# Local attention per 32 queries and 64 keys: scores in 64x32 parts of the array, two heads turned at once, values 64 keys deep

## The chip, the cores and the metric

The kernel runs on one core of a Trainium2 chip. The metric is the time of one execution on the device in microseconds: before the change the median of three runs is 1930.83 us (1930.39 to 1932.61). The core has five engines that run side by side and wait for each other through semaphores: TensorE (PE; its weight loads are shown as PEld), VectorE (DVE), ScalarE (ACT), GpSimd (POOL) and SyncE (SP), which issues the DMAs here.

## The reference

A short cross attention comes first, once. Then six layers run over four batches of 512 tokens with 128 channels. The part that matters here is the local attention of each layer, 16 heads of 64 channels:

```python
qkv = x @ Wqkv                        # Wqkv 128 x 3072
q = l2norm(q) * qs; k = l2norm(k) * ksc
q, k = rotary(q, scale), rotary(k, 1 / scale)
# windows of 32 queries; each sees its own 32 keys and the 32 before
sim = jnp.einsum('bhwie,bhwje->bhwij', bq, bk2) * QK_SCALE
mask = (it < jb) | (it > jb + w) | (jb == -1)
sim = jnp.where(mask, -jnp.finfo(sim.dtype).max, sim)
attn = jax.nn.softmax(sim, -1)
out = jnp.einsum('bhwij,bhwje->bhwie', attn, bv2)
...
return out @ Wo
```

A token shift stands before the attention, and a gated feed-forward part (layer norm, W1, Gelu, W2) behind it. All of it is float32.

## The kernel before

The order of the work is written out by hand. A *turn* is one layer of one batch: `it` counts 24 of them. A turn has four blocks `u` of 128 tokens, and a block four slots `s`, so that a turn has 16 slots. In each slot every engine does its part of a long pipeline; the constants `SCORE = 8`, `WEIGH = 9`, `TURN_P = 10`, `KEEP_P = 11`, `VALUES = 13` say how many slots after its projection a piece comes to that stage. Each engine executes its own list strictly in this order, so an instruction that waits holds everything behind it on its engine.

What one slot of attention does, for four pairs of heads (eight heads in two slots, `side` 0 and 1 being the first and the second head of a pair):

- TensorE, every second slot: a mask is written into the bank of the scores (L1011, two matmuls of 4 x 96 columns), and the scores are added on top (L1019). The queries are taken 64 at a time, so that each group sees KT = 96 keys: its own 64 and the 32 before. Each score matmul uses a part of 64 rows by 64 columns of the array, and four such parts lie in the array.
- VectorE: the maximum of each row over the 96 keys (L831, 4 x 96 elements a row), later the reciprocal of the sum (L910).
- ScalarE: four exponentials of 96 columns, each with the sum of its row (L682).
- GpSimd: the weights, exponentials times the inverse sum (L547). They are written at keys 32 to 127 of a tile of 128, whose first 32 columns are zero.
- TensorE: four turnings (transposes, L1063), one for each head, 128 x 128. ScalarE copies the result, 512 columns, into `probs_T` (L652, in the buffer `q_buf`).
- TensorE, every second slot: weighted values (L1037), 128 keys deep, 64 queries at a time, 16 matmuls on parts of 128 rows by 64 columns. The values of the second 64 queries lie in `v_last` as they came; those of the first 64 need the keys from 32 before the block on, and lie in `v_first`. The results fill one bank (`PS_O`, which is also the bank of the projection of v), and ScalarE copies them to `attn_T` (L706).

The values are copied from PSUM by ScalarE into `v_last` (L694), and SP then moves two parts of them to other partitions with two DMAs for each half of the heads (L407, L411, `spread_values`). In block 2 the same SP queue issues, behind them, the two DMAs of the next turn's shifted tokens (L417, L418), which ScalarE rounds at the start of block 3 (L636). On the first turn of four in each layer it loads the output projection's weights and on the second the feed-forward weights. `wait_ge` stands for a wait, and `after` for one that is left out where the value is zero or less.

Around this stand, on TensorE, the projections of q, k and v (L1089, three passes each), the turnings of the rotated q and k (L1079), the output projection (L1104, sixteen passes in slots (2,2) and (2,3)) and the feed-forward matmuls (L1150, L1127).

## Time and profile before

| | |
|---|---|
| median of three runs | 1930.83 us |
| the profiled execution | 1929.74 us, of which the span is 1928.0 us |
| busy | TensorE 1716.6 us (89%), VectorE 1555.1 (81%), ScalarE 1557.9 (81%), GpSimd 1021.7 (53%) |
| mean granted TensorE clock | 0.986 |
| DMA | 66.90 MB, 56087 packets, q1 13.9% of 16 engines |
| largest waits | GpSimd for ScalarE's seed 408.8 us, GpSimd for the inverse sum 333.0 us |

The span runs from the first to the last instruction. Busy times are shares of it; matmuls are pipelined and overlap, so a pass's duration is longer than the distance to the next one, and the distance is its price. Idle time on an engine that is not the bound (GpSimd here) costs nothing.

### The profile page before, as it was taken

The page shows a single profiled execution, that of the slowest core. Times are in us where ns is not written, and L with a number is a line of the kernel's source. Part 1 is how long each engine was busy: PE and PEld are TensorE (multiplying, and loading weights), DVE is VectorE, ACT ScalarE, POOL GpSimd, SP SyncE. Part 2 cuts the span into 40 slices and gives each one's busy share as a digit, 9 for nine tenths or more (in the row PEclk, how much of TensorE's full clock was granted, in tenths as well). Part 3 has the DMA queues.
Part 4 walks back from the last instruction along what each step waited for, and adds up shares of the span by engine and source line. Part 5 has one row for each costly group of instructions (what it writes and reads, how often), then busy time and mean ns, then how long its engine had stood idle before and what let it go on. Part 6 is the DMA issues. An engine that isn't in the chain of part 4 may idle for free.

```text
span 1928.0 us, 54925 instructions
## 1 busy us (share of the span) xinstructions
PE 1716.6 (89%) x18564; PEld 1198.5 (62%) x18564; DVE 1555.1 (81%) x3369; ACT 1557.9 (81%) x5312; POOL 1021.7 (53%) x1838
## 2 busy tenths in 40 slices
PE   2589999899899899999998998998999999989986
PEld 2466666666666666666666666666666666666653
DVE  6698887887888778878878878887788788788863
ACT  3388978978879889789789788898897897897872
POOL 1176555556556456455555565564565555555530
PEclk9699999999999999999999999999999999999998
DMA  3011111111111111111111211111111111111110
GB/s 102 22 37 32 33 34 28 35 47 39 30 36 29 29 39 45 37 28 30 36 28 45 47 28 30 36 27 42 39 35 36 28 22 39 38 27 27 23 22 22
DMA packets 56087, 66.90 MB, mean 35 GB/s; under 512 B 15431, under 2 KB 34501, under 8 KB 55813
## 3 DMA queue, kind: packets, MB, share of 16 engines
q1 hardware_dynamic: 55812, 63.40, 13.9%
q8 instruction: 154, 2.52, 0.6%
q14 instruction: 121, 0.98, 0.2%
HBM read 18.41 MB, written 1.05 MB: 10 GB/s over the span
## 4 chain that ended last, share of the span: by engine, by line
PE 41%; DVE 25%; ACT 18%; issue 14%; POOL 1%; SPq 0%; DMA 0%; ACTq 0%; DVEq 0%; POOLq 0%
PE ps L1104 9%; ACT exps L682 8%; PE ps L1089 8%; PE ps L1019 5%; DVE sin_part L843 4%; DVE neg_max L831 4%; DVE ps L864 4%; PE ps L1063 3%; PE ps L1127 3%; PE ps L1079 3%; PE ps L1037 3%; PE ps L1011 2%; DVE norm L850 2%; ACT gate_sb L657 2%; ACT q_buf L652 2%
## 5 line engine op out<-in xcount | busy, mean ns | idle before, releaser
L682 ACT ACTIVATE exps<-ps,neg_max 128x96 f32<-128x96 f32 x1536 | 509.2, 357 | 120.9 <-DVE neg_max L831 120.9
L547 POOL TENSOR_TENSOR probs<-exps,inv_sum 128x384 f32<-128x384 f32 x384 | 318.7, 830 | 334.1 <-DVE inv_sum L910 333.0
L571 POOL TENSOR_TENSOR rotated<-rotated,twice_inv_norm 128x512 f32<-128x512 f32 x384 | 401.1, 1045 | 28.4 <-POOL twice_inv_norm L533 0.9
L682 ACT ACTIVATION_READ_ACCUMULATOR exps<-ps,neg_max 128x1 f32 x1536 | 338.8, 221 | 0.0
L843 DVE TENSOR_TENSOR sin_part<-ps,rot 128x256 f32<-128x256 f32 x768 | 286.4, 415 | 9.0 <-ACT squares L713 9.0
L831 DVE TENSOR_REDUCE neg_max<-ps 128x4 f32<-128x384 f32 x384 | 208.8, 544 | 95.7 <-PE ps L1019 95.0
L1089 PE MATMUL ps<-wqkv_high,shifted_low 128*128 128x512 f32 x576 | 268.4, 466 | 11.9 <-DVE rotated L879 6.8
L879 DVE TENSOR_TENSOR rotated<-ps,sin_part 128x512 f32<-128x512 f32 x384 | 264.8, 690 | 14.3 <-PE ps L1079 4.3
L1079 PEld LDWEIGHTS ps<-const,rotated 128*128 128x128 f32 x1536 | 185.0, 141 | 130.2 <-issue 127.5
L864 DVE TENSOR_TENSOR ps<-ps,rot 128x512 f32<-128x512 f32 x384 | 264.6, 689 | 0.5 <-issue 0.5
L850 DVE TENSOR_REDUCE norm<-squares 128x8 f32<-128x512 f32 x384 | 259.5, 676 | 0.0
L521 POOL TENSOR_TENSOR correction<-seed 128x16 f32<-128x16 f32 x192 | 41.7, 217 | 408.8 <-ACT seed L717 408.8
L713 ACT ACTIVATE squares<-ps 128x512 f32<-128x512 f32 x384 | 246.0, 641 | 6.4 <-PE ps L1089 6.4
L1063 PE MATMUL ps<-const,probs 128*128 128x128 f32 x1536 | 230.9, 273 | 14.3 <-ACT q_buf L652 12.4
L652 ACT COPY q_buf<-ps 128x512 f32<-128x512 f32 x384 | 240.2, 626 | 0.8 <-PE ps L1063 0.8
L1079 PE MATMUL ps<-const,rotated 128*128 128x128 f32 x1536 | 232.2, 274 | 1.4 <-POOL rotated L571 1.4
L1063 PEld LDWEIGHTS ps<-const,probs 128*128 128x128 f32 x1536 | 186.8, 140 | 74.4 <-POOL probs L547 20.7
L1089 PE MATMUL ps<-wqkv_low,shifted_high 128*128 128x512 f32 x576 | 228.8, 397 | 0.0
L1089 PE MATMUL ps<-wqkv_high,shifted_high 128*128 128x512 f32 x576 | 228.4, 397 | 0.0
L674 ACT COPY k_T<-ps 128x512 f32<-128x512 f32 x192 | 120.6, 628 | 102.8 <-PE ps L1079 102.6
L1037 PE MATMUL ps<-q_buf,v_first 128*64 128x64 f32 x3072 | 131.6, 227 | 53.7 <-issue 53.0
L1104 PE MATMUL ps<-attn_T,wo_sb 128*128 128x512 f32 x384 | 175.3, 599 | 2.1 <-ACT attn_T L706 0.9
(163 smaller groups left out, 3043.6 us busy)
## 6 DMA issues: line engine op xcount, KB each, us to landing
v_first<-v_last SPq DMA_DIRECT2D x192, 128.0 KB, 2.2
v_first<-v_last SPq DMA_DIRECT2D x190, 64.0 KB, 2.1
wqkv_raw<-in_L_ffn_Wqkv_dram SPq DMA_DIRECT2D x48, 192.0 KB, 2.5
wo_sb<-in_L_ffn_Wo_dram SPq DMA_DIRECT2D x6, 512.0 KB, 5.1
shifted<-stream SPq DMA_DIRECT2D x24, 128.0 KB, 2.4
shifted<-stream SPq DMA_DIRECT2D x24, 127.8 KB, 2.3
w_sb<-in_L_ffn_W_dram SPq DMA_DIRECT2D x6, 341.0 KB
out_dram<-x_tok SPq DMA_DIRECT2D x4, 256.0 KB, 2.5
```

The source lines that it names most:

```text
L547: pool.tensor_tensor(probs[:, g, :, WINDOW:P], exps[:, g % 2, :, :], inv_sum[:, g % 2, :].rearrange("p (j k) -> p j k", k=1) .to_broadcast ...
L571: pool.tensor_tensor(rotated[:, cs, :].rearrange("p (h d) -> p h d", h=8), rotated[:, cs, :].rearrange("p (h d) -> p h d", h=8), twice_inv ...
L652: act.copy(probs_T[:, (s - KEEP_P) % 4, :, :], ps[:, PS_PT, :].rearrange("p (j q) -> p j q", j=4)).then_inc(pT_kept, 1)
L682: last = act.activation(exps[:, s % 2, j, :], ps[:, scores_bank(s), j * KT:(j + 1) * KT], ACT.Exp, bias=neg_max[:, s % 2, j:j + 1], accum_ ...
L831: dve.tensor_reduce(neg_max[:, s % 2, :], scores, AX, ALU.max, negate=True).then_inc(neg_max_ready, 1)
L843: last = dve.tensor_tensor(swapped[:, :, h, :], halves[:, :, 1 - h, :], part.to_broadcast([P, 8, HALF]), ALU.mult)
L850: dve.tensor_reduce(norm2[:, cs, :, 0], squares[:, cs % 2, :].rearrange("p (h d) -> p h d", h=8), AX, ALU.add).then_inc(norm2_ready, 1)
L864: dve.tensor_tensor(bank.rearrange("p (h d) -> p h d", h=8), bank.rearrange("p (h d) -> p h d", h=8), rot_table(ct, 0 if cs < 2 else 2, cu ...
L1063: last = nc.tensor.transpose(ps[:, PS_PT, P * j:P * (j + 1)], probs[:, (s - TURN_P) % SLOTS, j, :], ident)
L1079: last = nc.tensor.transpose(ps[:, PS_QKT, P * j:P * (j + 1)], rotated[:, s, P * j:P * (j + 1)], ident)
L1089: last = nc.tensor.matmul(out, x_part[:, u, tokens], w, start=(n == 0), stop=(n == 2))
L1104: last = nc.tensor.matmul(bank, wo_sb[:, j, :], attn_T[:, j, :], start=(j == 0), stop=(j == PAIRS - 1))
```

## The change

Everything in the attention now goes by windows of 32 queries and 64 keys: `KT` is 64 instead of 96.

- The scores of one pair of heads are eight matmuls (four windows, two heads) on parts of 64 rows by 32 columns, with 64 moving columns; there were four, on parts of 64 by 64 with 96 moving columns.
- Mask, maximum, exponentials and weights work on 4 x 64 instead of 4 x 96 elements a row.
- The weights of two pairs of heads lie side by side in 128 columns, so that one turning takes two: two turnings a slot instead of four, and a copy of 256 columns instead of 512. The zeroed columns are gone.
- The weighted values are 64 keys deep, on parts of 64 by 64: pairs with even numbers stand in rows 0 to 63, odd ones in rows 64 to 127. There are 32 matmuls of 32 columns instead of 16 of 64. The results of odd pairs go to the right half of the bank of the even scores, those of even pairs to the right half of `PS_O`; one copy of ScalarE takes both.
- Each window needs its own 64 keys of values at the right partitions. One window of four has them in place for each parity (`v_tokens`); three are moved (`v_moved`), by eight DMAs a half instead of two, in pieces of 128 columns.
- Two waits are new: the mask and scores wait for the copy of the values output of the slot before (`o_kept`), and the values wait for the exponentials of the even scores, since each pair of stages now shares a bank.
- The banks 2 and 3 are exchanged. `chunk_kept` writes an old wait in another form.

```diff
 BLOCKS = TOKENS // P
 SLOTS = 4
 PAIRS = HEADS // 2
-QT = 64
-KT = QT + WINDOW
+WINDOWS = P // WINDOW
+KT = 2 * WINDOW
...
-        probs_T = q_buf[:, 2 * PAIRS * P:].rearrange("p (a j q) -> p a j q", a=4, j=4)
+        probs_T = q_buf[:, 2 * PAIRS * P:3 * PAIRS * P].rearrange("p (a j q) -> p a j q", a=4, j=2)
...
-        v_first = sb("v_first", [P, 2, INNER])
-        v_last = sb("v_last", [P, 2, INNER])
+        v_tokens = sb("v_tokens", [P, 2, INNER])
+        v_moved = sb("v_moved", [P, 2, 3, INNER // 2])
...
-        probs = sb("probs", [P, 4, 4, P])
+        probs = sb("probs", [P, 4, 4, KT])
...
-        PS_V = PS_O = 2
-        PS_QKT, PS_S, PS_PT, PS_S_ODD, PS_FF = 3, 4, 5, 6, 7
+        PS_V = PS_O = 3
+        PS_QKT, PS_S, PS_PT, PS_S_ODD, PS_FF = 2, 4, 5, 6, 7
...
-                cols = slice(512 * half, 512 * half + 512)
-                sp.wait_ge(v_last_kept, 2 * b + half + 1)
-                sp.dma_start(v_first[QT:P, parity, cols], v_last[0:QT, parity, cols]
-                             ).then_inc(v_first_kept[half][parity], 16)
+                sp.wait_ge(v_kept, 2 * b + half + 1)
+                for even in (True, False):
+                    for place, window in enumerate((0, 2, 3) if even else (0, 1, 2)):
+                        low = 0 if even else KT
+                        source, into = (0, WINDOW) if window == 0 else (WINDOW * (window - 1), 0)
+                        rows = KT - into
+                        sp.dma_start(moved_pairs(low + into, rows, parity, place, half),
+                                     token_pairs(source, rows, parity, half, even)
+                                     ).then_inc(v_windows_kept[half][parity], 16)
                 if first:
                     return
-                sp.dma_start(v_first[WINDOW:QT, parity, cols], v_last[P - WINDOW:P, 1 - parity, cols]
-                             ).then_inc(v_before_kept[half][1 - parity], 16)
+                for even in (True, False):
+                    sp.dma_start(moved_pairs(0 if even else KT, WINDOW, parity, 0, half),
+                                 token_pairs(P - WINDOW, WINDOW, 1 - parity, half, even)
+                                 ).then_inc(v_before_kept[half][1 - parity], 16)
...
                     after(pool, pT_ready, G - 3)
-                    pool.tensor_tensor(probs[:, g, :, WINDOW:P], exps[:, g % 2, :, :],
+                    pool.tensor_tensor(probs[:, g, :, :], exps[:, g % 2, :, :],
...
                     act.copy(probs_T[:, (s - KEEP_P) % 4, :, :],
-                             ps[:, PS_PT, :].rearrange("p (j q) -> p j q", j=4)).then_inc(pT_kept, 1)
+                             ps[:, PS_PT, 0:2 * P].rearrange("p (j q) -> p j q", j=2)).then_inc(pT_kept, 1)
...
-                    act.copy(attn_T[:, 4 * half:4 * half + 4, P * block:P * (block + 1)],
-                             ps[:, PS_O, :].rearrange("p (j q) -> p j q", j=4)).then_inc(o_kept, 1)
+                    act.copy(attn_T[:, 4 * half:4 * half + 4, P * block:P * (block + 1)]
+                             .rearrange("p (j x) q -> p x j q", x=2),
+                             ps[:, PS_O:PS_S + 1, 2 * P:4 * P].rearrange("p x (j q) -> p x j q", j=2)).then_inc(o_kept, 1)
...
                     after(pe, exp_ready, K - SCORE)
+                    after(pe, o_kept, duos(it, u, s, VALUES - 1))
...
-                        for side, second in ((0, 0), (1, 1), (0, 1), (1, 0)):
-                            head = slice(side * DHEAD, (side + 1) * DHEAD)
-                            t0 = P * gu + QT * second
-                            last = nc.tensor.matmul(ps[second * QT:(second + 1) * QT, scores_bank(side), j * KT:(j + 1) * KT],
-                                                    q_T[head, gu % 2, pair, QT * second:QT * (second + 1)],
-                                                    k_T[head, pair, t0:t0 + KT], start=False, stop=(j == 3),
-                                                    skip_group_check=True)
+                        for window in range(WINDOWS):
+                            t0 = P * gu + WINDOW * window
+                            for side in range(2):
+                                head = slice(side * DHEAD, (side + 1) * DHEAD)
+                                last = nc.tensor.matmul(ps[window * WINDOW:(window + 1) * WINDOW, scores_bank(side),
+                                                           j * KT:(j + 1) * KT],
+                                                        q_T[head, gu % 2, pair, WINDOW * window:WINDOW * (window + 1)],
+                                                        k_T[head, pair, t0:t0 + KT], start=False, stop=(j == 3),
+                                                        skip_group_check=True)
                     last.then_inc(s_ready, 1)
                 if s % DUO and in_body(nominal, u, s, VALUES):
                     back = (s - VALUES) // SLOTS
                     block, half = (u + back) % BLOCKS, (s - VALUES) % SLOTS // DUO
                     pe.wait_ge(pT_kept, K - VALUES + 2)
                     after(pe, o_kept, duos(it, u, s, VALUES))
-                    after(pe, v_last_kept, values_before(it, u, s))
-                    pe.wait_ge(v_first_kept[half][block % 2], moved(it, u + back))
-                    after(pe, v_before_kept[half][(block - 1) % 2], moved(it, u + back - 1))
-                    for second in range(2):
-                        values = (v_last if second else v_first)[:, block % 2, :]
-                        for j in range(4):
-                            for side in range(2):
-                                at = P * (4 * half + j) + DHEAD * side
+                    after(pe, v_kept, values_before(it, u, s))
+                    pe.wait_ge(v_windows_kept[half][block % 2], 6 * moved(it, u + back))
+                    after(pe, v_before_kept[half][(block - 1) % 2], 2 * moved(it, u + back - 1))
+                    pe.wait_ge(exp_ready, min(K - SCORE, PER_TURN * TURNS))
+                    for window in range(WINDOWS):
+                        for j in (0, 2):
+                            for odd, side in ((0, 0), (1, 1), (0, 1), (1, 0)):
+                                pair = 4 * half + j + odd
+                                keys = slice(odd * KT, (odd + 1) * KT)
+                                if window == (3 if odd else 1):
+                                    at = P * pair + DHEAD * side
+                                    values = v_tokens[keys, block % 2, at:at + DHEAD]
+                                else:
+                                    place = (0, 1, 2)[window] if odd else (0, 0, 1, 2)[window]
+                                    at = P * (pair // 2) + DHEAD * side
+                                    values = v_moved[keys, block % 2, place, at:at + DHEAD]
+                                at = 2 * P + P * (j // 2) + WINDOW * window
                                 last = nc.tensor.matmul(
-                                    ps[side * DHEAD:(side + 1) * DHEAD, PS_O, P * j + QT * second:P * j + QT * (second + 1)],
-                                    values[:, at:at + DHEAD],
-                                    probs_T[:, (s - VALUES + side) % 4, j, second * QT:(second + 1) * QT],
-                                    start=(second == 0 and j == 0), stop=(second == 1 and j == 3), skip_group_check=True)
+                                    ps[side * DHEAD:(side + 1) * DHEAD, PS_S if odd else PS_O, at:at + WINDOW], values,
+                                    probs_T[keys, (s - VALUES + side) % 4, j // 2, WINDOW * window:WINDOW * (window + 1)],
...
                     after(pe, pT_kept, G)
-                    for j in range(4):
-                        last = nc.tensor.transpose(ps[:, PS_PT, P * j:P * (j + 1)], probs[:, (s - TURN_P) % SLOTS, j, :],
-                                                   ident)
+                    for j in range(2):
+                        last = nc.tensor.transpose(ps[:, PS_PT, P * j:P * (j + 1)],
+                                                   probs[:, (s - TURN_P) % SLOTS, 2 * j:2 * j + 2, :]
+                                                   .rearrange("p j k -> p (j k)"), ident)
```

The instructions as they stand on TensorE, from a mask to the next values stage (the shape is that of the result; `q_buf` holds both the queries and the turned weights). Before:

```order
L1011 MATMUL ps<-band_bf,ident_bf 128x384 [waits exp_ready,k_ready,q_ready]
L1011 MATMUL ps<-band_bf,ident_bf 128x384
L1019 MATMUL ps<-k_T,q_buf 64x96 x16
L1089 MATMUL ps<-wqkv_high,shifted_low 128x512 [waits shifted_ready,summed_ready,wqkv_low_ready,wqkv_high_ready]
...
L1089 MATMUL ps<-wqkv_high,shifted_low 128x512 [waits o_kept,v_last_kept]
...
L1063 MATMUL ps<-const,probs 128x128 [waits pT_kept,probs_ready]
L1063 MATMUL ps<-const,probs 128x128 x3
...
L1037 MATMUL ps<-q_buf,v_first 64x64 [waits v_first_1_0_kept,v_last_kept,v_before_1_1_kept,o_kept,pT_kept]
L1037 MATMUL ps<-q_buf,v_first 64x64 x7
L1037 MATMUL ps<-q_buf,v_last 64x64 x8
```

The same place after the change:

```order
L1029 MATMUL ps<-band_bf,ident_bf 128x256 [waits exp_ready,o_kept,k_ready,q_ready]
L1029 MATMUL ps<-band_bf,ident_bf 128x256
L1038 MATMUL ps<-k_T,q_buf 32x64 x32
L1121 MATMUL ps<-wqkv_high,shifted_low 128x512 [waits shifted_ready,summed_ready,wqkv_low_ready,wqkv_high_ready]
...
L1121 MATMUL ps<-wqkv_high,shifted_low 128x512 [waits o_kept,v_kept]
...
L1091 MATMUL ps<-const,probs 128x128 [waits pT_kept,probs_ready]
L1091 MATMUL ps<-const,probs 128x128
...
L1066 MATMUL ps<-q_buf,v_moved 64x32 [waits v_windows_0_0_kept,v_before_0_1_kept,v_kept,exp_ready,o_kept,pT_kept]
L1066 MATMUL ps<-q_buf,v_moved 64x32 x7
L1066 MATMUL ps<-q_buf,v_tokens 64x32
L1066 MATMUL ps<-q_buf,v_moved 64x32
L1066 MATMUL ps<-q_buf,v_tokens 64x32
```

The 16 score matmuls became 32, the 16 of the values 32, the turnings two instead of four; the mask's wait has `o_kept` in addition, which before stood only at the projection of v some matmuls later, and the values' wait has `exp_ready`. One of four windows reads `v_tokens`, in alternation with `v_moved`.

On SP's queue, in block 2, around the shifted tokens. Before:

```order
L407 DMA v_first<-v_last 64x512
L411 DMA v_first<-v_last 32x512
L407 DMA v_first<-v_last 64x512
L411 DMA v_first<-v_last 32x512
L417 DMA shifted<-stream 64x512
L418 DMA shifted<-stream 64x511
```

After:

```order
L411 DMA v_moved<-v_tokens 32x2x128
L411 DMA v_moved<-v_tokens 64x2x128 x2
L411 DMA v_moved<-v_tokens 32x2x128
L411 DMA v_moved<-v_tokens 64x2x128 x2
L417 DMA v_moved<-v_tokens 32x2x128 x2
L434 DMA shifted<-stream 64x512
L435 DMA shifted<-stream 64x511
```

Two DMAs stood between the wait for the copy of v and the shifted tokens; now eight do.

## Rows read from the trace of the kernel before

**Rows 1.** The page: busy time, share of the span and instructions of each engine.
```profile
PE 1716.6 (89%) x18564; PEld 1198.5 (62%) x18564; DVE 1555.1 (81%) x3369; ACT 1557.9 (81%) x5312; POOL 1021.7 (53%) x1838
```

**Rows 2.** The page: the chain that ended last, shares of the span.
```profile
PE 41%; DVE 25%; ACT 18%; issue 14%; POOL 1%; SPq 0%; DMA 0%; ACTq 0%; DVEq 0%; POOLq 0%
PE ps L1104 9%; ACT exps L682 8%; PE ps L1089 8%; PE ps L1019 5%; DVE sin_part L843 4%; DVE neg_max L831 4%; DVE ps L864 4%; PE ps L1063 3%; PE ps L1127 3%; PE ps L1079 3%; PE ps L1037 3%; PE ps L1011 2%; DVE norm L850 2%; ACT gate_sb L657 2%; ACT q_buf L652 2%
```

**Rows 3.** Windows of one turn: length, busy us by engine, clock, DMA.
```profile
979.35:988.00 8.65, 8.19 (x120) 6.48 (x113) 8.00 (x19) 8.31 (x31) 6.32 (x13) 1.00 0.11 27
988.00:1012.00 24.00, 23.95 (x213) 15.57 (x212) 16.40 (x37) 15.78 (x60) 13.69 (x23) 1.00 0.13 29
1012.00:1035.00 23.00, 19.96 (x239) 14.49 (x237) 21.48 (x48) 20.74 (x76) 12.15 (x25) 1.00 0.26 68
1035.00:1054.39 19.39, 17.54 (x210) 12.06 (x212) 16.36 (x36) 18.90 (x58) 10.28 (x19) 1.00 0.10 22
```

**Rows 4.** Chain of waits in time, two slots: start, us, engine, line, passes.
```profile
1046.27 0.48 PE ps L1011 x2
1046.75 0.82 PE ps L1019 x32
...
1049.17 0.44 PE ps L1063 x4
...
1050.90 1.08 PE ps L1037 x32
```

**Rows 5.** Timeline of TensorE: start, us, line; eight passes of the output projection.
```profile
1004.38 3.70 PE L1104 MATMUL ps<-attn_T,wo_sb 128*128 128x512 f32 x8
```

**Rows 6.** Windows, L1019 alone: x counts passes, then weight loads, touching each.
```profile
1026.57:1026.60 0.03, 0.02 (x4) 0.03 (x4) 1.00 0.00 0
1026.60:1026.70 0.10, 0.10 (x4) 0.10 (x8) 1.00 0.00 0
1026.70:1026.74 0.04, 0.04 (x8) 0.04 (x12) 1.00 0.00 0
```

**Rows 7.** Groups by line: busy us, mean ns, idle before and its releaser.
```profile
L682 ACT ACTIVATE exps<-ps,neg_max 128x96 f32<-128x96 f32 x1536 | 509.2, 357 | 120.9 <-DVE neg_max L831 120.9
...
L850 DVE TENSOR_REDUCE norm<-squares 128x8 f32<-128x512 f32 x384 | 259.5, 676 | 0.0
...
L652 ACT COPY q_buf<-ps 128x512 f32<-128x512 f32 x384 | 240.2, 626 | 0.8 <-PE ps L1063 0.8
...
L831 DVE TENSOR_REDUCE neg_max<-ps 128x4 f32<-128x384 f32 x384 | 208.8, 544 | 95.7 <-PE ps L1019 95.0
...
L1104 PE MATMUL ps<-attn_T,wo_sb 128*128 128x512 f32 x384 | 175.3, 599 | 2.1 <-ACT attn_T L706 0.9
...
L636 ACT CAST shifted_high<-shifted 128x128 fp32r<-128x128 f32 x96 | 32.9, 344 | 8.1 <-DMA shifted<-stream 8.0
```

**Rows 8.** Waits of the whole span: us in total, times, longest us.
```profile
PE ps L1011 <- ACT exps L682: 36.7, 75, 0.7
...
ACT shifted_high L636 <- DMA shifted<-stream: 8.0, 6, 2.0
```

**Rows 9.** Timeline of SP's queue: start, duration of the issue, line.
```profile
1148.69 0.46 SPq L407 DMA_DIRECT2D v_first<-v_last  x1
1149.20 0.59 SPq L411 DMA_DIRECT2D v_first<-v_last  x1
...
1150.47 0.60 SPq L418 DMA_DIRECT2D shifted<-stream  x1
```

**Rows 10.** Timeline of ScalarE: start, us, line, idle before in brackets.
```profile
1154.29 0.65 ACT L713 ACTIVATE squares<-ps 128x512 f32<-128x512 f32 x1
1154.78 0.34 ACT L636 CAST shifted_high<-shifted 128x128 fp32r<-128x128 f32 x1
...
1158.66 0.59 ACT L674 COPY k_T<-ps 128x512 f32<-128x512 f32 x1 [3.06 <-PE ps L1079]
```

More of the change, by code:

```diff
@@ L414, in shift_tokens, with token_pairs, moved_pairs @@
+            def token_pairs(row, rows, parity, half, even):
+                cols = v_tokens[row:row + rows, parity, 512 * half:512 * half + 512]
+                pairs = cols.rearrange("p (a x c) -> p a x c", x=2, c=P)
+                return pairs[:, :, 0, :] if even else pairs[:, :, 1, :]
+            def moved_pairs(row, rows, parity, place, half):
+                return v_moved[row:row + rows, parity, place, 256 * half:256 * half + 256].rearrange("p (a c) -> p a c", c=P)
             def shift_tokens(b):
@@ L1042, in slot @@
+                                    probs_T[keys, (s - VALUES + side) % 4, j // 2, WINDOW * window:WINDOW * (window + 1)],
+                                    start=(window == 0 and j == 0), stop=(window == 3 and j == 2), skip_group_check=True)
                     last.then_inc(o_ready, 1)
@@ L1072, in slot @@
                     pe.wait_ge(rotated_ready, c + 1)
[L1074 to L1077 removed]
+                    chunk_kept(pe, it, u, s)
                     for j in range(4):
```

35 lines of the change are left out of this document (17 added, 18 removed).

## The prediction

> **What bounds the kernel now.** I read the engine table first, then the chain of waits, then the windows of one turn, and only then single lines. In the engine table [rows 1] the reader is to see three engines close together: TensorE 89% of the span, VectorE and ScalarE 81% each, GpSimd 53%. No engine alone explains the time. The chain [rows 2] says the same: 41% TensorE, 25% VectorE, 18% ScalarE, 14% issue, spread over fifteen lines. One turn (a layer of one batch, 16 slots) lasts 75.04 us, and 24 of them make 1801 us of the 1928.0 us span. Its four windows [rows 3] are the important view. From 988 to 1012 TensorE is busy 23.95 of 24.00 us (the output projection lies there): TensorE bounds these 5 slots. From 1012 to 1035 VectorE has 21.48 and ScalarE 20.74 of 23.00 us, TensorE only 19.96: VectorE bounds 5 slots. From 1035 to 1054.39 ScalarE has 18.90 of 19.39 us: it bounds 4 slots (the Gelu and its table loads). In the first window, 2 slots, all three stand at 8.00 to 8.31 of 8.65 us. So the bound changes hands within a turn, and a saving counts only where its own engine is full.
>
> **TensorE, pass by pass.** A float32 matmul appears in the trace as two passes. The prices of now: the two mask matmuls 0.48 us, 32 score passes 0.82 us, four turnings 0.44 us, 32 value passes 1.08 us [rows 4]. What a pass costs when it has the array alone is read from the output projection: eight passes of 512 columns in 3.70 us, of which 0.60 is the last one's own duration, so 3.10/7 = 0.443 us for one, or 0.86 ns a column [rows 5, 7]. By that price 96 columns take 83 ns and 64 columns 55 ns. The small parts do work side by side: four score passes are in flight within 1026.57 to 1026.60, no fifth joins until after 1026.70, and then four more join in 0.04 us [rows 6]. Eight such groups of four at 83 ns are 0.66 us, and 0.16 us is left of the 0.82 for the first weights and the last pass. The value parts are 128x64, so two passes run at a time: sixteen groups in 1.08 - 0.16 = 0.92 us, 57 ns each, where 64 columns cost 55.
>
> Scores after: 32 matmuls are 64 passes of 64 columns, over eight parts of 64x32. Eight at a time gives eight groups of 55 ns, 0.44 us, and four starts were seen in 0.04 us [rows 6], so eight need about 0.06 us and the group is as long as its starts: 8 x 0.06 + 0.16 = 0.64 us. I take 0.65, a gain of 0.17 us. Bounds: if only four run at a time, 16 x 0.055 + 0.16 = 1.04 us, a loss of 0.22; if what is paid is the measured mean of a pass, 0.82/32 = 25.6 ns, 64 passes are 1.64 us, a loss of 0.82. Values after: 64 passes of 32 columns with 64 columns of weights, over four parts. Their columns would take 27 ns, but today no part takes new weights faster than every 57 ns, so I let the weights set the group: 16 x 0.055 = 0.88 against 0.92, a gain of 0.04 us. Bounds: 16 x 0.027 = 0.43 if weights hide behind the other parts (gain 0.5), and 16 x (0.055 + 0.027) = 1.31 if they don't overlap at all (loss 0.38). The mask matmuls go from 384 to 256 columns: a third of 0.48 us is 0.16 at most; a part of it is not columns, I take 0.11. Two turnings instead of four in each slot: 0.22 us a slot, 0.44 a pair of slots. A pair of slots has one score stage and one value stage, so TensorE gains 0.17 + 0.04 + 0.11 + 0.44 = 0.76 us a pair.
>
> The Trainium skill speaks against this change: "TensorEngine Tiling (Array Packing)", Performance Considerations, gives each matmul an overhead of about 60 cycles, so that one column costs as much as sixty, and warns against tiling a side that is already small. By that page 64 score passes would be 64 x 25 ns = 1.6 us, not 0.65. The trace stands nearer to another page, "TensorE: Matmul & The Clock Gate", Part 3, which has passes on different parts of the array start some 4 ns apart: here four started within 0.03 us [rows 6]. The first rule stays as a rival below.
>
> **The other engines.** The slope of ScalarE over columns is (626 - 344)/384 = 0.73 ns, from a copy of 512 and a cast of 128 columns [rows 7]. Each exponential loses 32 columns, 23 ns, four in a slot 0.09 us; the copy of the turned weights loses 256 columns, 0.19 us. Together 0.28 us a slot. On VectorE the maximum reads 128 columns less at (676 - 544)/128 = 1.03 ns: 0.13 us a slot [rows 7]. GpSimd weighs 256 instead of 384 columns; it is busy 53% and gains nothing that counts. The new joint copy of the values output reads two banks with the same 512 columns; I cost it at nothing.
>
> **Sum, in two ways.** By windows of the turn, each with the engine that is full in it: 2 slots x 0.13 (the smallest of the three gains) + 2.5 pairs x 0.76 + 5 slots x 0.13 + 4 slots x 0.28 = 0.26 + 1.90 + 0.65 + 1.12 = 3.93 us, times 24 = 94 us. By the chain [rows 2], shares of 1928.0 us: exponentials 8% x 23/357 = 10; neg_max 4% x 132/544 = 19; scores 5% x 0.17/0.82 = 20; turnings L1063 3% x 1/2 = 29; values 3% x 0.04/1.08 = 2; masks 2% x 0.11/0.48 = 9; copy L652 2% x 188/626 = 12: 101 us. I take 97 us.
>
> **What the change adds.** First, a wait. The odd half of the values output now lies in the bank of the even scores, so the mask matmuls wait not only for the exponentials of the slot before but for the values copy behind them on ScalarE. Today 75 of 192 mask stages stand waiting for the exponentials, 36.7 us in all [rows 8]; there the copy comes 0.5 us later (an instruction of 512 columns holds ScalarE 0.49 us, 1154.29 to 1154.78 [rows 10]). Behind the masks stand the scores, and for these waits VectorE's maximum: 75 x 0.5 = 37 us. It could be nothing, where the queues shift so that TensorE arrives later anyway, or 192 x 0.5 = 96 us. The value stage's new wait for the exponentials adds nothing: it already waits for the copy of v, which stands behind the same exponentials.
>
> Second, the queue of SP. A half of the values is now moved by eight DMAs instead of two. One issue holds SP 0.46 to 0.60 us, and the first two start 0.51 us apart [rows 9]; six more are 3.1 to 3.6 us for each half. The moved values are needed about seven slots later, so they are hidden. But in block 2 the two transfers of shifted tokens stand behind them in the same queue; the second was issued at 1150.47 [rows 9], and ScalarE rounds them at 1154.78 [rows 10]. Now they land some 3.4 us later. ScalarE then has nothing to do for 3.06 us before L674 anyway [rows 10], and some slack before that, so an ordinary turn pays nothing. In the 6 turns that also load the feed-forward weights the tokens were already late (8.0 us in 6 waits [rows 8]); there twelve more issues come ahead, 6.6 us, of which 3 are covered: up to 4 us x 5, of which I take 10 us.
>
> 97 - 37 - 10 = 50 us. The profiled execution took 1929.74 us (span 1928.0), 1.1 us under the median of 1930.83, so the forecast is 1880 us.
>
> **Rivals.**
> 1. A pass costs a fixed time, not columns: 64 score passes 1.64 us, 64 value passes at the same price 1.64 us (1.08 now). A pair of slots then costs TensorE 0.82 + 0.56 - 0.55 = 0.83 us more, 6.6 us a turn. TensorE's 69.64 busy us of the turn's 75.04 [rows 3] become 76.2, and half of its 5.4 us of waiting stays: 78.9 us, +3.9 x 24 = +93, about 2023 us. For it: the mean of a pass is 25.6 ns today, and 192 x 64 = 12,288 more passes hang on it. Against it: groups of four that start together [rows 6]. It decides the sign from a mean of roughly 17 ns a score pass on: 64 x 17 = 1.09 us, 0.44 over my 0.65, and 5% x 0.44/0.82 = 52 us of the chain. This is the case on the other side.
> 2. Only four parts run at a time, since each neighbour in the order differs from the last in the row alone, not in the column: scores 1.04 instead of 0.65 us. In the chain that is 5% x 0.39/0.82 = 46 us: 1926 us, hardly a change.
> 3. The new wait at the masks takes everything: 96 instead of 37 us: 1939 us, slightly slower. Against it: in the TensorE window [rows 3] the exponentials are done long before.
> 4. The values are bound by neither weights nor starts (0.5 us gained a pair, part of it on the chain, 3% x 0.46/1.08 = 25 us) and the new wait costs half, 18 us less: 1837 us.
>
> **How the numbers follow.** Chances: the forecast and its near surroundings (1850 to 1905) 0.46, rival 1 0.19, rival 2 0.13, rival 3 0.10, rival 4 0.12. About 0.2% (4 us) is what a measurement of this kernel can tell from no change. Faster: 0.46, 0.12, and 0.08 of rival 2, 0.66. Same: 0.04 of rival 2 and 0.03 of rival 3, 0.07. Slower: the rest of these two and rival 1, 0.27. The range of 8 in 10 goes from 1825 (rival 4 with some more) to 1985 (the lighter part of rival 1). Those of faster cases alone would be 1835 to 1910.
>
> **What would show it.** Scores: from the first score pass to the next projection 0.65 us, eight starts before the first group ends; 1.0 is rival 2, 1.6 is rival 1. Values: the stage near 1.1 us. TensorE's busy time in the first TensorE window lower by some 2 us in 24. The wait of the mask matmuls no longer for the exponentials but for the attn_T copy, in more than 75 places. ScalarE's wait for the shifted tokens above 8.0 us, but under 25. The prediction is wrong if the score stage is longer than now, or if ScalarE or TensorE waits for the moved values at all.

## The result and the profile after

| | before | after |
|---|---|---|
| median | 1931.72 us (1930.06 to 1934.32, 6 runs) | 1920.07 us (1917.85 to 1925.52, 6 runs) |
| ratio | | 0.9943, 95% interval 0.9925 to 0.9961 |
| profiled execution | 1929.74 us, span 1928.0, clock 0.986 | 1917.85 us, span 1916.0, clock 0.969 |
| DMA packets | 56087 | 203419 |

The kernel is 11.7 us faster, and some 51 us were forecast. The time lies in the forecast range, the sign is right, and the size is wrong by 40 us. The page of after, engines and chain, to be laid beside [rows 1, 2]:

```profile
PE 1645.8 (86%) x30084; PEld 1133.8 (59%) x30084; DVE 1508.1 (79%) x3369; ACT 1436.5 (75%) x5312; POOL 940.2 (49%) x1837
...
PE 38%; DVE 22%; ACT 20%; issue 12%; SPq 6%; DMA 1%; POOL 1%; ACTq 0%; DVEq 0%; POOLq 0%
```

Every engine has less to do: TensorE 71 us less, VectorE 47, ScalarE 121, GpSimd 82. The span is only 12 us shorter. What is new in the chain is "SPq 6%": the queue of SP, absent before, now sets part of the end. The groups by line, against [rows 7]:

```profile
L698 ACT ACTIVATE exps<-ps,neg_max 128x64 f32<-128x64 f32 x1536 | 464.3, 323 | 159.5 <-DVE neg_max L848 156.3
...
L848 DVE TENSOR_REDUCE neg_max<-ps 128x4 f32<-128x256 f32 x384 | 157.9, 411 | 115.3 <-PE ps L1038 113.8
L668 ACT COPY q_buf<-ps 128x256 f32<-128x256 f32 x384 | 153.8, 400 | 0.8 <-PE ps L1091 0.8
```

The exponentials went from 357 to 323 ns, the maximum from 544 to 411, the copy of the turned weights from 626 to 400. The slopes of the forecast gave 334, 412 and 438: right within a tenth. The stages of TensorE, in the chain of waits (start, us, line, passes), to be laid beside [rows 4]:

```profile
1040.16 0.79 PE ps L1038 x53
...
1042.54 0.22 PE ps L1091 x2
...
1044.05 1.06 PE ps L1066 x64
```

The scores (L1038, 64 passes, of which this chain counts 53) cost 0.79 us for 0.82, the turnings (L1091) 0.22 for 0.44 a slot, the values (L1066) 1.06 for 1.08. The next score stage is slower, by the same view:

```profile
1047.04 0.86 PE ps L1038 x54
```

From its first pass to the next projection a score stage takes 0.79 us in the median of all 192 stages, but about a quarter of them take 0.84 or more, and the mean is 0.82, that of before. Neither of the rivals in which small passes are dear has come true. But the waits of the whole span have changed, against [rows 8]:

```profile
ACT exps L698 <- DVE neg_max L848: 156.3, 192, 1.9
DVE neg_max L848 <- PE ps L1038: 113.8, 106, 4.2
ACT shifted_high L652 <- DMA shifted<-stream: 108.3, 24, 10.8
PE ps L1029 <- ACT attn_T L722: 92.5, 114, 1.9
PE ps L1066 <- ACT exps L698: 16.9, 21, 1.6
```

The masks (L1029) wait for the copy of the values output 114 times, 92.5 us. They waited 75 times, 36.7 us, for the exponentials. ScalarE waits 108.3 us for the shifted tokens, where it was 8.0. The values (L1066) wait for the exponentials in 21 places, 16.9 us, where they never did. Nobody waits for the moved values themselves. The last view shows where in the program the time is. It has whole turns, from the first mask of one to that of the next (length, busy us of TensorE, its weight loads, VectorE, ScalarE and GpSimd, clock). First one turn of before:

```profile
985.67:1060.73 75.06, 69.66 (x767) 48.62 (x767) 62.24 (x137) 63.75 (x221) 42.45 (x77) 1.00 0.16 38
```

and of after an ordinary turn and two of the turns that load the feed-forward weights:

```profile
980.72:1053.60 72.88, 65.64 (x1247) 45.22 (x1248) 60.26 (x138) 58.74 (x221) 39.09 (x77) 1.00 0.25 63
...
1053.60:1132.30 78.70, 67.86 (x1247) 46.78 (x1248) 60.32 (x138) 58.65 (x221) 39.09 (x77) 0.96 0.24 57
...
457.24:537.08 79.84, 70.94 (x1246) 48.67 (x1247) 60.53 (x138) 59.05 (x221) 39.18 (x78) 0.91 0.23 57
```

All turns of before but the first two last 75.03 to 75.07 us. Of after, most others last 72.8 to 73.3 (a few 74.0), 2.1 less. The five that load weights last 79.8, 77.6, 78.7, 77.3 and 76.5, on average 78.0: 2.9 us *more* than before. The first turn went from 57.4 to 61.1. So the change gains 2.1 us in an ordinary turn, and six turns are longer than they were.

What happens there stands in the timeline of SP's queue of after, to be laid beside [rows 9] (start, duration, line):

```profile
1057.16 3.95 SPq L411 DMA_DIRECT2D v_moved<-v_tokens  x6
1061.15 1.99 SPq L417 DMA_DIRECT2D v_moved<-v_tokens  x2
1063.19 0.59 SPq L392 DMA_DIRECT2D w_sb<-in_L_ffn_W_dram  x1
...
1073.26 4.91 SPq L411 DMA_DIRECT2D v_moved<-v_tokens  x6
1078.21 1.28 SPq L417 DMA_DIRECT2D v_moved<-v_tokens  x2
1079.54 0.59 SPq L434 DMA_DIRECT2D shifted<-stream  x1
1080.17 0.60 SPq L435 DMA_DIRECT2D shifted<-stream  x1
```

The weights' loads hold the queue from 1063.19 to 1073.22. Behind them stand eight moves of values (1073.26 to 1079.49), and only then the two loads of tokens. The same turn of before has the loads of weights for nearly as long (9.0 us), but two short moves behind them:

```profile
1067.46 0.33 SPq L392 DMA_DIRECT2D w_sb<-in_L_ffn_W_dram  x1
...
1076.50 0.47 SPq L407 DMA_DIRECT2D v_first<-v_last  x1
1077.01 0.59 SPq L411 DMA_DIRECT2D v_first<-v_last  x1
1077.65 0.60 SPq L417 DMA_DIRECT2D shifted<-stream  x1
```

ScalarE in after meanwhile (start, us, line, idle before in brackets):

```profile
1071.22 0.64 ACT L730 ACTIVATE squares<-ps 128x512 f32<-128x512 f32 x1
...
1082.62 0.30 ACT L652 CAST shifted_high<-shifted 128x128 fp32r<-128x128 f32 x1 [10.76 <-DMA shifted<-stream]
```

It stands for 10.76 us, as its next instruction needs tokens that are issued behind everything else. TensorE then runs dry, and its clock falls (same columns as the turns):

```profile
1074.00:1078.00 4.00, 4.00 (x79) 2.66 (x77) 2.72 (x7) 0.00 (x0) 0.37 (x1) 1.00 0.29 69
1078.00:1082.00 4.00, 0.22 (x1) 0.00 (x0) 2.75 (x7) 0.00 (x0) 1.25 (x2) 0.90 0.42 97
1082.00:1086.00 4.00, 2.67 (x7) 1.56 (x8) 0.27 (x1) 3.38 (x15) 0.00 (x0) 0.50 0.01 3
```

From 1078 to 1082 TensorE is busy 0.22 us. Directly behind that its granted clock is 0.50, the lower of the two levels (1.2 and 2.4 GHz), so the first work of the resumed turn is slow as well.

### The profile page after: what moved, and what is told of

Same layout as the page of the kernel before. It is cut to its first block, busy times and chain, and to the rows that moved or that the text cites. A ratio compares the mean times of both kernels' runs of the same rounds, so it can differ in the third digit from the quotient of the medians.

```text
span 1916.0 us, 79494 instructions
## 1 busy us (share of the span) xinstructions
PE 1645.8 (86%) x30084; PEld 1133.8 (59%) x30084; DVE 1508.1 (79%) x3369; ACT 1436.5 (75%) x5312; POOL 940.2 (49%) x1837
## 2 busy tenths in 40 slices
DMA packets 203419, 106.27 MB, mean 55 GB/s; under 512 B 33830, under 2 KB 200100, under 8 KB 203044
## 3 DMA queue, kind: packets, MB, share of 16 engines
q14 instruction: 129, 1.06, 0.2%
## 4 chain that ended last, share of the span: by engine, by line
PE 38%; DVE 22%; ACT 20%; issue 12%; SPq 6%; DMA 1%; POOL 1%; ACTq 0%; DVEq 0%; POOLq 0%
ACT exps L698 9%; PE ps L1121 8%; PE ps L1136 7%; PE ps L1038 6%; DVE sin_part L860 3%; PE ps L1066 3%; ACT attn_T L722 3%; PE ps L1159 3%; DVE neg_max L848 3%; PE ps L1105 3%; DVE ps L881 3%; PE ps L1029 2%; SPq L411 2%; DVE norm L867 2%; PE ps L1182 2%
## 5 line engine op out<-in xcount | busy, mean ns | idle before, releaser
L698 ACT ACTIVATE exps<-ps,neg_max 128x64 f32<-128x64 f32 x1536 | 464.3, 323 | 159.5 <-DVE neg_max L848 156.3
L563 POOL TENSOR_TENSOR probs<-exps,inv_sum 128x256 f32<-128x256 f32 x384 | 236.1, 615 | 369.1 <-DVE inv_sum L927 360.5
L698 ACT ACTIVATION_READ_ACCUMULATOR exps<-ps,neg_max 128x1 f32 x1536 | 328.5, 214 | 0.0
L1066 PE MATMUL ps<-q_buf,v_moved 64*64 64x32 f32 x9216 | 219.7, 222 | 35.2 <-issue 17.4
L848 DVE TENSOR_REDUCE neg_max<-ps 128x4 f32<-128x256 f32 x384 | 157.9, 411 | 115.3 <-PE ps L1038 113.8
L730 ACT ACTIVATE squares<-ps 128x512 f32<-128x512 f32 x384 | 242.1, 630 | 7.2 <-PE ps L1121 7.2
L1066 PEld LDWEIGHTS ps<-q_buf,v_moved 64*64 64x64 f32 x9216 | 201.1, 136 | 74.4 <-issue 73.9
L1091 PE MATMUL ps<-const,probs 128*128 128x128 f32 x768 | 150.2, 278 | 31.2 <-ACT q_buf L668 30.3
L1182 PE MATMUL ps<-ff_in,w_sb 128*114 128x512 f32 (+1 forms) x288 | 151.4, 611 | 27.9 <-DVE gate_sb L958 24.7
L1038 PE MATMUL ps<-k_T,q_buf 64*32 64x64 f32 x12288 | 169.7, 224 | 0.0
```

Source lines behind the costliest of these rows:

```text
L698: last = act.activation(exps[:, s % 2, j, :], ps[:, scores_bank(s), j * KT:(j + 1) * KT], ACT.Exp, bias=neg_max[:, s % 2, j:j + 1], accum_ ...
L730: act.activation(squares[:, s % 2, :], ps[:, s % 2, :], ACT.Square).then_inc(squares_ready, 1)
L1038: last = nc.tensor.matmul(ps[window * WINDOW:(window + 1) * WINDOW, scores_bank(side), j * KT:(j + 1) * KT], q_T[head, gu % 2, pair, WINDO ...
L1066: last = nc.tensor.matmul(ps[side * DHEAD:(side + 1) * DHEAD, PS_S if odd else PS_O, at:at + WINDOW], values, probs_T[keys, (s - VALUES + ...
```

## The experiments

Three causes were in question: the queue of SP (tokens late behind more DMAs; Q in the expectations), the new wait of the masks for `o_kept` (W), and, for the score stage that cost 0.79 us and not 0.65, how fast TensorE is supplied with passes (S). The first four kernels shared one chip and runs of the kernel before with a median of 1933.72 us, the last four another chip and 1931.87. Times are compared as they stand; where two kernels ran on different chips, their distance is uncertain by some 2 us more.

### Tokens first in the queue

```diff
+                        if (u, s) == (2, 2) and nominal + 1 < TURNS:
+                            sp.wait_ge(shifted_ready, BLOCKS * (it + 1))
+                            shift_tokens((i + 1) % BATCHES)
                         ago, half = v_chunk(nominal, u, s)
                         if half is not None:
                             spread_values(BLOCKS * it + u - ago, half, ...)
-                        if (u, s) == (2, 2) and nominal + 1 < TURNS:
-                            ...
```

> The changed kernel with one thing other: in block 2 SP issues the two transfers of shifted tokens ahead of the eight that move values. Theory Q (the queue of SP took the gain): ScalarE's 2.6 to 3.9 us in front of L652 in an ordinary turn go, the turns that load feed-forward weights keep most of theirs (their stall is 8.7 to 10.8 us, of which 5 go). Time 1920 less 5 x 4 and up to 18 x 0.8, so 1890 to 1905 us. Rival C (that wait is covered by ScalarE's wait for TensorE behind the output projection): the ordinary turn stays at 73.0 us, only the feed-forward turns shorten, 1900 to 1910 us. Rival W (the mask's new wait took it all): 1915 to 1920 us.

Measured: 1888.46 us (1887.43 to 1890.15), ratio to before 0.9771 (0.9757 to 0.9785), 32 us faster than after, or 33 by the two ratios to before. That is a little faster than any of the three ranges had it. Its waits:

```profile
ACT exps L698 <- DVE neg_max L848: 162.8, 198, 1.9
...
PE ps L1029 <- ACT attn_T L722: 94.2, 118, 1.8
ACT shifted_high L652 <- DMA shifted<-stream: 21.2, 6, 4.5
```

ScalarE's wait fell from 108.3 to 21.2 us. By turns: the five that load weights went from 78.0 to between 72.7 and 73.9, the first from 61.1 to 55.7; that is some 23 + 5 = 28 of the 32 us. Most ordinary turns stayed at 72.7 to 73.0 where after had 72.8 to 73.3, although in after ScalarE waited 2.6 to 3.9 us for tokens in each of them (2.92 us at 1001.90, for one). That wait costs nothing; only the long ones do. In this the rival C was right. The masks' wait did not move.

### Weight loads later too

```diff
-                        if (u, s) == (2, 1) and i == 1 and 1 < nominal < TURNS:
+                        if (u, s) == (2, 3) and i == 1 and 1 < nominal < TURNS:
                             sp.wait_ge(stream_ready, BATCHES * (layer + 1))
```

on top of the edit above.

> As before it, and the 13 loads of the feed-forward weights are issued behind the values of block 2 instead of ahead of them (slot (2,3) of the queue instead of (2,1)). Theory Q: no turn is longer than the ordinary 73.0 us any more (they were 76.6 to 79.9 in five), 25 us less than the changed kernel plus what the startup had, 1888 to 1896 us. If the weights now come too late for slot (3,3), VectorE waits there instead and some of it comes back.

Measured: 1889.06 us (1886.18 to 1889.67), ratio 0.9770 (0.9755 to 0.9785). The wait for tokens falls to 1.7 us in one place, at the start of the program, and the time is that of the first experiment. So the waits that were left in the five turns (3.0 to 4.5 us each) were free: ScalarE can wait some 4 us here before anyone notices.

### Eight DMAs in the kernel before

```diff
-                sp.dma_start(v_first[QT:P, parity, cols], v_last[0:QT, parity, cols]
-                             ).then_inc(v_first_kept[half][parity], 16)
+                for n in range(6):
+                    low, high = 10 * n, (64 if n == 5 else 10 * n + 10)
+                    sp.dma_start(v_first[QT + low:QT + high, parity, cols], v_last[low:high, parity, cols]
+                                 ).then_inc(v_first_kept[half][parity], 16)
```

and the second move cut in two in the same way; what waits for the moves counts six and two of them instead of one. The bytes and rows stay, and each half takes eight issues.

> The kernel before with each of its two moves of values cut by rows into pieces, eight DMAs in place of two, the same bytes. Theory Q: the queue alone makes the kernel before slower, by some 5 us in each of the feed-forward turns and 4 at the start, 25 to 35 us, about 1960 us; L636 waits for DMA about 100 us. Rival: the price of the queue hangs on the 512 byte pieces and their 203,419 packets, not on the issues: then this costs under 10 us.

Measured: 1963.61 us (1960.17 to 1965.76), ratio 1.0157 (1.0140 to 1.0175): 30 us slower. Waits:

```profile
ACT shifted_high L640 <- DMA shifted<-stream: 109.8, 24, 9.9
...
PE ps L1015 <- ACT exps L686: 39.3, 75, 1.4
```

The wait for tokens is that of after (108.3 there), and SP's queue has 6% of the chain, as there. The ordinary turns last 75.03 to 75.07 us, as in before to the hundredth. The five with weight loads last 79.4, 79.2, 80.9, 79.8 and 80.7, 4.9 more on average, and the first 63.6 instead of 57.4. 5 x 4.9 + 6.2 = 31 us, all of the loss. The packets number 68352 and the bytes 67.03 MB, far from the 203419 and 106.27 MB of after: it is the issues that cost, not the small pieces.

### The wait of the masks in the kernel before

```diff
                     after(pe, exp_ready, K - SCORE)
+                    after(pe, o_kept, duos(it, u, s, VALUES - 1))
```

> The kernel before with the new wait alone: the mask and score matmuls wait for ScalarE's copy of the values output too. Prediction's term: 75 x 0.5 = 37 us slower, 1968 us. If queues shift so that it is absorbed: under 10 us. The changed kernel has 114 such waits, 92.5 us in all, so up to 1990 us by the theory that it is paid in full.

Measured: 1985.43 us (1984.60 to 1990.73), ratio 1.0278 (1.0259 to 1.0296): 52 us slower, with no work added.

```profile
ACT exps L682 <- DVE neg_max L831: 163.5, 219, 2.0
DVE neg_max L831 <- PE ps L1020: 141.0, 123, 1.8
PE ps L1012 <- ACT attn_T L706: 93.0, 110, 1.6
```

Each turn lasts 77.20 us:

```profile
1013.28:1090.48 77.20, 70.23 (x766) 48.55 (x767) 62.41 (x138) 63.87 (x221) 42.47 (x77) 1.00 0.16 38
```

2.15 us a turn, 24 times, is 52 us. The clock is 1.00 and each engine's busy time is that of before within 0.6 us: the loss is waiting alone. The masks wait 93.0 us in 110 places, nearly the 92.5 in 114 of after. So the changed kernel bears a wait of the same length; what it costs there, no run shows. The wait's delay seems to be handed on: masks, scores, maximum, exponentials, and the next copy of the values output stands behind those exponentials on ScalarE. For this speaks that VectorE's wait for the scores grew from 95.0 to 141.0 us and ScalarE's for the maximum from 120.9 to 163.5. The exponentials now have 14% of the chain, against 8% in [rows 2].

### The values copy ahead of the exponentials

The block with `act.copy(attn_T...)` is moved up, from behind the exponentials to ahead of them in ScalarE's slot; the rest is as in the second experiment. If the masks wait for a copy that stands behind the exponentials, then the copy should stand ahead of them.

> The kernel e2 with ScalarE's copy of the values output moved ahead of the four exponentials of its slot. Theory W (the mask's new wait costs because the copy stands behind the exponentials that TensorE waits for anyway): ScalarE idles 166 us in front of the exponentials in e2, waiting for the maximum, and the copy falls into that idle time; the masks again wait for the exponentials alone, as before the change. The alone-measured price of the wait was 52 us on the kernel before; of it 25 to 50 us come back, 1840 to 1864 us. Rival: ScalarE is late in these slots anyway, or the copy delays the exponentials: within 8 us of e2's 1889 us.

Measured: 1907.80 us (1907.16 to 1909.51), ratio 0.9878 (0.9862 to 0.9894), 19 us *slower* than the second experiment, outside of both expectations.

```profile
PE ps L1029 <- ACT exps L707: 120.1, 146, 1.7
...
ACT attn_T L698 <- PE ps L1066: 43.8, 71, 5.9
```

The masks still wait, now for the exponentials and longer (120.1 us in 146 places, for 94.5 in 117). And the copy itself stands in 71 places until the values are computed, with the exponentials behind it. The remedy failed: one wait took the place of the other, and a new one came.

### The scores in two halves

The score stage is cut behind its first two pairs of heads: 32 passes, then the projection of that slot, then the other 32 passes. The rest is as in the second experiment.

> The kernel e2 with the score stage cut in two: pairs 0 and 1, then the projection of the slot (three long passes), then pairs 2 and 3. It tells why 64 score passes take 0.79 us and not 0.65. In the changed kernel 24 passes start at 7 ns from each other, all later ones at about 17 ns. Theory S (the passes waiting in TensorE's queue start at 7 ns, after that they come only as fast as they are handed over, 17 ns): both halves, 32 passes each, start almost wholly at 7 ns, about 0.25 us from first to last instead of 0.64 for the 64. Rival A (the array or its banks hold the later passes at 17 ns): the second half starts no faster than the end of the stage does today, 0.45 us or more. The scores come 0.7 us later for VectorE, so the kernel as a whole is slower than e2 by 5 to 60 us whichever holds.

Measured: 2001.70 us (2000.18 to 2002.97), ratio 1.0363 (1.0349 to 1.0377). It is 113 us slower than the second experiment, where 5 to 60 were expected, since the maximum waits until behind the projection (251.8 us in 159 places, for 108.2 in 107). What it was made for is the length of each half, in the timeline of TensorE (start, us, line, passes):

```profile
1050.38 0.45 PE L1038 MATMUL ps<-k_T,q_buf 64*32 64x64 f32 x32
1051.66 0.45 PE L1085 MATMUL ps<-k_T,q_buf 64*32 64x64 f32 x32
```

Each half lasts 0.45 us including the last pass's own 0.22; from first start to last it is 0.24. In the uncut stage of after, the slower one shown above, the starts can be counted (window, us, busy with passes, then with weight loads that touch it):

```profile
1046.96:1047.02 0.06, 0.06 (x8) 0.06 (x13) 1.00 0.00 0
1046.96:1047.10 0.14, 0.13 (x16) 0.14 (x24) 1.00 0.00 0
1046.96:1047.21 0.25, 0.24 (x32) 0.25 (x33) 1.00 0.05 14
1046.96:1047.38 0.42, 0.41 (x40) 0.42 (x44) 1.00 0.29 77
1046.96:1047.53 0.57, 0.56 (x57) 0.57 (x60) 1.00 0.41 101
1046.96:1047.67 0.71, 0.70 (x64) 0.71 (x64) 1.00 0.38 92
```

32 passes start in 0.25 us, one every 7 to 8 ns; the other 32 take 0.46 us, one every 14 ns (0.40 us in the stage at 1040.16, one every 12 to 13). The expectation had misread this as 24 passes and 17 ns. In the cut stage both halves run at the first speed. So the slow half isn't slow by what it computes; it is slow because 32 passes stand directly in front of it. That those 32 had been waiting in TensorE's queue and the rest come only as fast as they are supplied (S) fits, and is not shown: a limit behind the array that recovers during the projection would give the same. The Trainium skill, "TensorE: Matmul & The Clock Gate", Part 3, The mechanism, speaks of a 64-deep reorder window, out of which weight loads are pulled ahead. 32 passes and their 32 weight loads are 64 instructions, and the count of this trace agrees with that.

### Each turning twice

```diff
-                    for j in range(2):
+                    for j in (2, 3, 0, 1):
                         last = nc.tensor.transpose(ps[:, PS_PT, P * j:P * (j + 1)],
-                                                   probs[:, (s - TURN_P) % SLOTS, 2 * j:2 * j + 2, :]
+                                                   probs[:, (s - TURN_P) % SLOTS, 2 * (j % 2):2 * (j % 2) + 2, :]
```

on top of the second experiment: four turnings a slot, as in before, of which two are not read.

> The kernel e2 with each turning of the weights made twice, four a slot as before the change, the doubles into the idle half of the bank. The prediction's largest term was 29 us for halving them (3% of the chain). If the terms of the sum are sized right: 1889 + 29 = 1918 us, 20 to 38 us slower than e2. If TensorE is no longer the bound once the masks wait for ScalarE: under 12 us.

Measured: 1899.17 us (1895.71 to 1900.77), ratio 0.9830 (0.9814 to 0.9846). 10 us over the second experiment (12 by the ratios, as the chips differ), where the sum had 29 for this term. The reason is in its waits: the masks wait 69.7 us for the copy, for 94.5 without the extra turnings, and the values 2.0 us for the exponentials, for 20.3. TensorE comes later to places where it waits anyway, and 43 us of the added work go into these two waits. What the turnings are worth in the kernel before, without the masks' new wait, was not run.

### And the copy of 512 columns

```diff
                     act.copy(probs_T[:, (s - KEEP_P) % 4, :, :],
-                             ps[:, PS_PT, 0:2 * P].rearrange("p (j q) -> p j q", j=2)).then_inc(pT_kept, 1)
+                             ps[:, PS_PT, :].rearrange("p (j q) -> p j q", j=4)).then_inc(pT_kept, 1)
```

on top of the one before it, with `probs_T` four places wide again.

> The kernel before this one (turnings doubled) with ScalarE copying all 512 columns of the turned weights instead of 256, as before the change. The prediction's term is 12 us (188 ns of 384 copies, 72 us of work, of which the chain held a sixth). If ScalarE became the tighter engine through the mask's wait: 20 to 50 us over e7. If it is covered: under 5 us.

Measured: 1913.63 us (1912.97 to 1919.37), ratio 0.9914 (0.9899 to 0.9929): 14.5 us over it, where the sum had 12: between the expectations, and near the term. The copy lasts 624 ns again, 403 without the edit.

## Why the prediction was wrong

The sum was 97 us of work saved, less 37 for the wait of the masks, less 10 for the queue of SP: 50. Two terms of it failed: the queue, put at 10 us, cost 32, and the masks' wait, put at 37, cost 52. The runs give each of the three its own size:

| term | forecast | measured | from |
|---|---|---|---|
| work saved | 97 | 96 | 1985.4 - 1889.1: the fourth and the second experiment, both with the masks' wait |
| wait of the masks | -37 | -52 | the fourth experiment against before |
| queue of SP | -10 | -32 | after against the first experiment (the third gives -30) |
| sum | 50 | 12 | measured 11.7 |

That the sum closes is nearly arithmetic, since the runs lie in a row between before and after. What is not arithmetic is that the queue costs 30 in the kernel before and 32 in the changed one. The masks' wait was priced in the kernel before alone. Its length is the same in both (93.0 and 92.5 us), but that it costs 52 in the changed kernel too is an assumption, and the 96 of work saved hang on it.

**The queue of SP is the larger error.** The prediction had the mechanism (tokens behind the moves, late in the turns that load weights, nothing in an ordinary turn), and its last point held exactly. Its size failed in three ways.

- It counted "twelve more issues, 6.6 us" at 0.46 to 0.60 us each. An issue of the new moves takes 0.62 us in the median and up to 2.0; in the turn shown the two groups of eight hold the queue for 6.0 and 6.3 us, where two moves took 1.1. ScalarE's wait in the five turns grew from 1.25 us on average (0.5 to 2.0) to 9.5.
- Of this it took 3 us as covered and 4 as the most a turn could lose, and then kept 2, half of it, without a reason. The five turns lost 4.5 us each against the first experiment, 5.0 against an ordinary turn: all of the wait beyond the free 4 us. Behind the pause TensorE also works at the lower clock (0.91 to 0.98 over such a turn, 1.00 in before); how much of the loss is clock, no run separates.
- It left out the first turn, where 20 moves stand ahead of the tokens from 104.01 to 121.71 and ScalarE waits 4.99 us: 5 us more.

"In the 6 turns that also load the feed-forward weights" was misread, too: of the six waits of 8.0 us in all [rows 8] one, 1.7 us, is at the start of the program. The sum went by five turns, so it did no harm. What would have shown the queue was named with "above 8.0 us, but under 25". 108.3 us came, of which 54 are the free waits of 17 ordinary turns and 1.7 the one at the start; the five turns and the first have 9.0, 9.1, 10.8, 9.8, 8.7 and 5.0.

**The wait of the masks.** The sum took the 75 places where the masks already waited, times 0.5 us, the length of the copy. The places were nearly the right ones, and the delay in them was not. If the mask stages of before and of the fourth experiment are laid side by side, 73 of the 75 wait for the copy, 81.2 us in all for 35.3 before: 1.11 us each for 0.48, so 0.63 more and not 0.5, or 46 us. The 37 new places add 11.9 us, 0.32 each. In the turn at 1013.28 four stages wait 0.66, 0.34, 1.59 and 1.15 us; in the turn of before at 985.67 the same four wait 0.18, 0, 0.64 and 0.67. That is 2.25 us more, near the 2.15 that the turn lost. The third of them grew by 0.95 us, twice the copy, which fits a delay that is handed on to the next stage. The sum had no term for that. The check "more than 75 places" was right.

**The other new wait.** The prediction had the values' wait for the exponentials add nothing. It is 16.9 us in 21 places in after. All idle time of TensorE ahead of the values fell, however, from 53.7 to 35.2 us, so it may have cost nothing as forecast. No run takes it out.

**The work saved.** The total, 97 for 96, is right if the assumption above holds; its parts were less so. The score stage was to fall to 0.65 us and came to 0.79, since the groups of eight hold only for the first 32 passes; "eight starts before the first group ends" was seen (8 within 0.06 us). Over all stages the mean did not fall at all (0.82). Values came to 1.06 for 1.04, turnings to 0.22 as forecast. By the typical stage TensorE thus saves 0.6 us a pair of slots (masks 0.11, scores 0.03, turnings 0.44, values 0.02) and not 0.76. The turnings' term of 29 us, a half of their share of the chain, measured 10 in the changed kernel, and the copy's of 12 measured 14.5. The terms of masks, maximum, exponentials and values were not run alone; with 10 + 15 of 96 accounted for, how the other 71 divide among them is open.

**The rivals.** The first (a fixed price per pass, 1.6 us for the scores) fell: passes on different parts started every 7 to 14 ns. By the Trainium skill, "TensorEngine Tiling (Array Packing)", Instruction Overhead, with some 60 cycles for each matmul, 64 x 25 ns would be 1.6 us, an estimate. The stage took 0.79, so here the measurement decides against it. The second (four at a time, 1.04) fell with the eight starts; its 1926 us lies nearest to the measured 1920 by luck. The third (the masks' wait takes 96 us) was half true: the wait was dearer than forecast, but not by that much. The fourth fell with the values at 1.06 us. No rival had the queue of SP as its mechanism. Both signs by which the prediction would have called itself wrong, a score stage longer than before and a wait for the moved values, stayed away in the typical stage, and the size was wrong all the same: neither sign watched the two terms that failed.

The edit of the first experiment makes the kernel 2.3% faster than before, instead of 0.6%. Whether the masks' 52 us can be had back is open: the one remedy that was run made it worse, and splitting the wait, so that the odd scores' mask goes first and only the even ones wait, was not run.

## What to carry to other kernels

When a change issues more DMAs from a queue, follow that queue through the worst stretch of the program, not the typical one: write down all that is issued ahead of each urgent transfer there, weights included, and put the urgent one first. Price a new wait by how late its releaser comes once the delay has gone round the loop, not by the releaser's own duration alone: here the copy of 0.5 us cost 0.63 on average in the old places and 0.95 in the worst one of a turn. And a share of the chain is not what is lost or gained when its instruction doubles or halves: where the same engine waits a few instructions later, work moves into that wait. That is seen here in the direction of added work alone.

## What the runs showed of the hardware

- Passes on different parts of the array start 7 to 8 ns apart for the first 32 of a stage and 12 to 14 ns apart behind them. 64 passes of 64 columns cost as much (0.79 us) as 32 of 96 columns (0.82).
- A DMA that moves values in after takes SP 0.62 us to issue in the median, at 64 KB as at 32, against 0.46 and 0.59 for the two moves of before [rows 9]. It lands 1.9 to 2.1 us after its issue starts. The Trainium skill, "DMA: Bandwidth & Descriptors", Issuing engines are not separate DMA queues, calls the sequencer's time to initiate a DMA usually small beside the DMA itself. Here one issue is a third of one DMA, and the issues stand in line: eight of them last 5.3 to 6.3 us, and a 6% share of the chain hung on them.
- A pause cost twice. After 4 us with TensorE busy 0.22, its granted clock stood at 0.50 for the next 4 us. Ordinary turns were touched too: in the second experiment turns last either 73.0 us at a mean clock of 1.00 or 74.0 at 0.98 (one has 73.4 at 1.00), where those of before, from the third on, all stood at 75.0 and 1.00.
